# Mega-kernel of two attention and feed-forward layers: moving six weight folds beside the row scatter, a third staging tile for expert weights, and an earlier layer norm

**Trace summary.** The page is one execution under the profiler, slowest core; times in us unless marked ns, Lnnn a source line. Parts: engine busy times, 40 slices in busy tenths (PEclk is TensorE's granted clock), DMA queues, the critical chain, the costliest instruction groups (busy, mean ns, idle before and its releaser), DMA issues. The chain is left out here.

```text
span 1866.4 us, 28904 instructions
## 1 busy us (share of the span) xinstructions
PE 1685.9 (90%) x10260; PEld 837.4 (45%) x10261; DVE 1075.2 (58%) x2338; ACT 697.6 (37%) x1412; POOL 477.6 (26%) x538
## 2 busy tenths in 40 slices
PE   5599999499999547999999999999799999999999
PEld 2344444166566313444444444444344444444444
DVE  6888885122222247778888887777574333334332
ACT  5334433122222226666666666666331111111000
POOL 3010111577777414234223322222000000000000
PEclk7599999799999868999999999999999999999999
DMA  6353550545545450001000000000211000000001
GB/s 197 100 171 108 173 186 29 197 164 184 170 159 179 147 180 24 1 12 32 4 1 24 24 1 1 1 1 1 84 53 36 33 15 32 23 1 1 1 34 57
DMA packets 68426, 132.61 MB, mean 71 GB/s; under 512 B 15184, under 2 KB 25808, under 8 KB 66768
## 3 DMA queue, kind: packets, MB, share of 16 engines
q1 hardware_dynamic: 52976, 80.12, 12.9%
q0 software_dynamic: 11616, 43.52, 7.1%
q10 hardware_dynamic: 3712, 7.34, 1.1%
HBM read 88.75 MB, written 42.21 MB: 70 GB/s over the span
## 5 line engine op out<-in xcount | busy, mean ns | idle before, releaser
L1903 POOL TENSOR_SCALAR p<-p,rinv 128x512 f32<-128x512 f32 x256 | 184.7, 734 | 435.5 <-DVE rinv L2116 435.5
L2046 ACT ACTIVATE p<-psS,nmx 128x512 f32<-128x512 f32 x256 | 173.8, 683 | 137.2 <-DVE nmx L2120 137.1
L2125 DVE TENSOR_TENSOR pT<-psT,pT 128x512 f16<-128x512 f32 x256 | 174.7, 683 | 49.4 <-ACT pT L2039 49.3
L1606 ACT ACTIVATE f_silu<-f_psG 128x512 f32<-128x512 f32 x64 | 38.2, 597 | 398.1 <-PE f_psU L155 398.0
L1655 DVE SCALAR_TENSOR_TENSOR f_silu<-f_psU,f_silu 128x512 f32<-128x512 f32 x64 | 44.3, 691 | 218.2 <-ACT f_silu L1606 218.2
L2039 ACT ACTIVATE pT<-psT 128x512 f16<-128x512 f32 x256 | 138.9, 594 | 82.4 <-PE psT L1946 80.0
L2120 DVE TENSOR_REDUCE nmx<-psS 128x1 f32<-128x512 f32 x256 | 163.7, 681 | 3.9 <-PE psS L1932 1.9
L1919 PE MATMUL psQK<-xT_later,wqc 128*128 128x512 f16 x384 | 97.9, 393 | 14.6 <-DVE K L2101 14.6
L1932 PE MATMUL psS<-K,Q 64*128 64x512 f16 x768 | 106.4, 383 | 1.0 <-ACT p L2046 1.0
L1946 PE MATMUL psT<-ident,p 64*128 64x64 f32 x2048 | 91.9, 230 | 16.0 <-DVE pT L2125 16.0
L153 PE MATMUL f_psG<-xT_later,f_w 128*128 128x512 f16 x256 | 98.0, 383 | 9.0 <-DVE xT_later L133 9.0
(11 more groups left out here) (314 smaller groups left out, 3584.1 us busy)
## 6 DMA issues: line engine op xcount, KB each, us to landing
e_raw<-in_w_e POOLq DMA_DIRECT2D x19, 768.0 KB, 4.6
f_raw<-in_w SPq DMA_DIRECT2D x12, 1024.0 KB, 4.8
expert_inputs<-zeros SPq DMA_DIRECT2D x8, 1280.0 KB, 6.0
e_x<-expert_inputs SPq DMA_DIRECT2D x39, 256.0 KB, 3.0
expert_outputs<-e_y SPq DMA_DIRECT2D x39, 256.0 KB, 2.0
x<-in_x SPq DMA_DIRECT2D x4, 1024.0 KB, 7.1
r_wo<-in_woT SPq DMA_DIRECT2D x16, 256.0 KB, 3.2
r_wq<-in_wq SPq DMA_DIRECT2D x16, 256.0 KB, 3.0
```

The source lines that it names most:

```text
L1903: nc.gpsimd.tensor_scalar(p32[n % 2][h][:, :], p32[n % 2][h][:, :], rinv[:, n % 2, h:h + 1], 1.0, ALU.mult, ALU.mult).then_inc(s_norm, 1)
L2046: nc.scalar.activation(p32[i][h][:, :], psS[h][:, :], ACT.Exp, bias=nmx[:, i, h:h + 1], accum_out=rsum[:, i, h:h + 1]).then_inc(s_exp, 1)
L2125: nc.vector.tensor_tensor(half_of(n, part, 1), turned_half(part), half_of(n, part, 0), ALU.subtract).then_inc(s_tlo, 1)
```

**Starting point.**

- device time, median of 3: 1862.2 us (1860.63 to 1864.72)
- the profiled execution: 1868.14 us, span 1866.4 us
- PE busy: 1685.9 us (90%)
- DVE busy: 1075.2 us (58%)
- ACT busy: 697.6 us (37%)
- GpSimd (POOL) busy: 477.6 us (26%)
- DMA: 132.61 MB, mean 71 GB/s

**Reference program.**

```python
x = x + L0_xattn(ctx_512, layernorm(x))   # sparse mask of the top 30% of each row of sim = Q K^T; A blended with the normed x
x = x + L0_ffn(layernorm(x))              # 8 experts, top 2 by router, plus one shared expert
x = x + L1_xattn(layernorm(x), ctx_512)   # 16 heads; folded weights, softmax
x = x + L1_ffn(layernorm(x))              # hidden size 2048, silu(gate) * up

# the part of L1_xattn whose weights are folded per head ahead of time:
q_hk  = (hidden_q @ Wq.T).reshape(b, s, H, K)
q_big = einsum('bshk,hkq->bshq', q_hk, w_kc_q)
q_r   = einsum('bshq,hqr->bhsr', q_big, W_qr)
k_r   = einsum('bld,hdr->bhlr', kv_rope, W_kr)
...
ctx_lat = einsum('bhsd,hkd->bshk', ctx_c, w_kc_kv)
out   = ctx_lat.reshape(b, s, H * K) @ Wo.T
```

**Change tried.**

- The 16 heads are no longer folded four to a step: `HEADS` gives four to step 0, two each to steps 1 to 3, and six to the tail after the steps, where they stand between PE's last shared-expert products, beside the scatter. There a fold waits for `s_place`.
- The zeroing of the scatter's target is issued in heads 4 to 7, two stores each, instead of one store each in heads 6 to 13.
- The expert weights have three staging tiles instead of two, all three filled in the first stage; the rope part of GpSimd's program has one output tile instead of two.
- In the combine stage the norm is done tile by tile instead of over all four tiles. Loads of attention weights move from ACT's queue in the attention stage to SP's queue, the first of them into the combine stage.
- The norm of batch 0 for the last feed-forward is done within the attention of the last batch, and the feed-forward's first weights are loaded there, into parts of xT no longer read and one tile.

```diff
--- before.py
+++ after.py
...
@@ -250,6 +251,9 @@
 
     T = B * NT
     MIX = 1
+
+    HEADS = [range(0, 4), range(4, 6), range(6, 8), range(8, 10), range(10, H)]
+    STEP = [b for b, hs in enumerate(HEADS) for _ in hs]
 
     def full(p):
         return p - (p > MIX)
...
@@ -434,10 +438,14 @@
                     load_query(h + 1)
                 if hh == 1 and 1 <= b and b + 1 < B:
                     load_x(b + 1, s_x)
-                if h >= 6 and h < 6 + E:
-                    store_zeros(h - 6)
-                if h in (12, 13):
-                    expert_load(sp, e_raw, s_eraw, d["w13_e"], d["w2_e"], h - 12)
+                if 4 <= h < 8:
+                    store_zeros(2 * (h - 4))
+                    store_zeros(2 * (h - 4) + 1)
+                if h == 8:
+                    expert_load(sp, e_raw, s_eraw, d["w13_e"], d["w2_e"], 0)
+                if h == 9:
+                    expert_load(sp, e_raw, s_eraw, d["w13_e"], d["w2_e"], 1)
+                    expert_load(sp, e_raw, s_eraw, d["w13_e"], d["w2_e"], 2)
                 if h + 1 < H:
                     load_kr(h + 1)
             store_pair(H // 2 - 1)
...
@@ -668,9 +680,17 @@
             silu(f, 1)
             for p in range(2, 6):
                 hidden(f, p - 2)
+                if p == 4:
+                    wc_out(HEADS[B][0])
+                    prepared(HEADS[B][0])
                 silu(f, p)
+            wc_out(HEADS[B][1])
             hidden(f, 4)
             hidden(f, 5)
+            prepared(HEADS[B][1])
+            for h in HEADS[B][2:]:
+                wc_out(h)
+                prepared(h)
 
         @block.vector
         def _(v):
...
@@ -1021,9 +1043,15 @@
             for p in range(2, 6):
                 hidden(f, p)
                 hidden_low(f, p - 1)
+                if p == 4:
+                    folded_low(HEADS[B][0])
             hidden_low(f, 5)
+            folded_low(HEADS[B][1])
             for t in range(NT):
                 take(f, t)
+                if t > 0:
+                    folded_low(HEADS[B][1 + t])
+            folded_low(HEADS[B][5])
 
         @block.tensor
         def _(pe):
@@ -1045,9 +1073,13 @@
 
                 pe.wait_ge(s_ra, 64 * (h + 1))
                 upto(pe, s_plo, h)
-                upto(pe, s_s8, h // 4)
-                if h % 4 < 2:
-                    upto(pe, s_lo, 4 * (h // 4))
+                b = STEP[h]
+                if b < B:
+                    upto(pe, s_s8, b)
+                else:
+                    pe.wait_ge(s_place, 1)
+                if h < HEADS[b].start + 2:
+                    upto(pe, s_lo, 4 * b)
                 for t in range(Q3):
                     last = nc.tensor.matmul(psA[:, 0:R], r_kcq[:, t, :], r_qr[:, t, :], start=t == 0, stop=t == Q3 - 1)
                 last.then_inc(s_wcps, 1)
...
@@ -1159,20 +1191,22 @@
             for n in range(NT):
                 similar(0, n)
             for b in range(B):
-                f, h, more = b - 1, 4 * b, b + 1 < B
+                f, hs, more = b - 1, HEADS[b], b + 1 < B
                 scores(f)
                 gate(f, 0)
-                folded(h)
+                folded(hs[0])
                 up(f, 0)
-                folded_query(h)
+                folded_query(hs[0])
                 if more:
                     projected(b + 1, 0)
                     projected(b + 1, 1)
                 gate(f, 1)
                 gate(f, 2)
-                folded(h + 1)
+                if len(hs) == 4:
+                    folded(hs[1])
                 up(f, 2)
-                folded_query(h + 1)
+                if len(hs) == 4:
+                    folded_query(hs[1])
                 if more:
                     similar(b + 1, 0)
                     similar(b + 1, 1)
...
@@ -1209,20 +1245,31 @@
             gate(f, 1)
             pe.wait_ge(s_iota, 1)
             pe.wait_ge(s_hot, 1)
-            pe.wait_ge(s_plo, H)
             chosen = both[:, :, :].rearrange("p t e -> p (t e)")
             nc.tensor.matmul(psA[:, 0:T * E], tri[:, :], chosen, start=True, stop=True)
             nc.tensor.matmul(psA[:, T * E:2 * T * E], ones[:, :], chosen, start=True, stop=True).then_inc(s_cnt, 1)
             for p in range(2, 6):
                 gate(f, p)
+                if p == 3:
+                    folded(HEADS[B][0])
+                if p == 5:
+                    folded(HEADS[B][1])
                 up(f, p)
+                if p == 3:
+                    folded_query(HEADS[B][0])
+                if p == 5:
+                    folded_query(HEADS[B][1])
             for t in range(NT):
                 down(f, t)
+                if t > 0:
+                    folded_query(HEADS[B][1 + t])
+                folded(HEADS[B][2 + t])
+            folded_query(HEADS[B][5])
 
 
 def expert_raw(sc):
-    return ([sc.sb(f"e_raw{i}", [P, KD * HE]) for i in range(2)],
-            [sc.sem(f"e_raw_loaded{i}") for i in range(2)])
+    return ([sc.sb(f"e_raw{i}", [P, KD * HE]) for i in range(3)],
+            [sc.sem(f"e_raw_loaded{i}") for i in range(3)])
 
 
 def expert_piece(m):
@@ -1234,7 +1281,7 @@
 
     e, m = n // 3, n % 3
     src = w13[m, e, :, :, :] if m < 2 else w2[e, :, :, :]
-    sp.dma_start(raw[n % 2][:, :].rearrange("p (k n) -> p k n", k=expert_piece(m)[0]), src).then_inc(s_raw[n % 2], 16)
+    sp.dma_start(raw[n % 3][:, :].rearrange("p (k n) -> p k n", k=expert_piece(m)[0]), src).then_inc(s_raw[n % 3], 16)
 
 
 def stage_experts(nc, keep, d, scratch, raw, s_raw):
...
@@ -1295,8 +1342,8 @@
 
             load(0, 0)
             load(1, 1)
-            for n in range(2, 5):
-                sp.wait_ge(s_wlo, n - 1)
+            for n in range(3, 6):
+                sp.wait_ge(s_wlo, n - 2)
                 expert_load(sp, raw, s_raw, w13, w2, n)
 
             def turn(t, q, r, weights):
...
@@ -1367,25 +1414,23 @@
-                if n >= 2:
-                    pool.wait_ge(s_cst[q], 16 * (n // 2))
+                if n >= 1:
+                    pool.wait_ge(s_cst, 16 * n)
                 nc.gpsimd.tensor_copy(st[:, 0, :], same[q])
                 pool.drain()
                 nc.gpsimd.tensor_tensor(st[:, 1, :], same[q], st[:, 0, :], ALU.subtract).then_inc(s_rot, 1)
                 pool.wait_ge(s_rot, 2 * n + 2)
-                pool.dma_start(scratch.kvs[n, :, :], st[:, :, :].rearrange("p l n -> p (l n)")).then_inc(s_cst[q], 16)
+                pool.dma_start(scratch.kvs[n, :, :], st[:, :, :].rearrange("p l n -> p (l n)")).then_inc(s_cst, 16)
...
...
@@ -1525,7 +1570,8 @@
     HW = NJ * P
     with ExitStack() as ctx:
         sc = Scope(nc, ctx)
-        raw, s_raw = first or ffn_raw(sc, tag, NJ)
+        early, s_early = first
+        raw, s_raw = ffn_raw(sc, tag, NJ)
         wup = [[sc.sb(f"{tag}_w{m}_{par}", [P, 2, KD, HW], FP16) for m in range(2)] for par in range(2)]
         wdn = [sc.sb(f"{tag}_w2_{par}", [P, 2, NJ, D], FP16) for par in range(2)]
         hT = [sc.sb(f"{tag}_hT{par}", [P, NJ, 2, S], FP16) for par in range(2)]
...
@@ -1571,23 +1615,24 @@
                     sp.wait_ge(s_out, 16 * B * NT)
 
             def split_hi(a, g, par, m):
-                a.wait_ge(s_raw[m], 16 * g + 16)
-                nc.scalar.activation(split_dst(par, m)[:, 0, :], raw[m][:, :], ACT.Copy, scale=SC).then_inc(s_whi, 1)
+                if isinstance(g, int) and g == 0:
+                    a.wait_ge(s_early[m], 16)
+                else:
+                    a.wait_ge(s_raw[m], 16 * g)
+                src = early[m] if isinstance(g, int) and g == 0 else raw[m][:, :]
...
...
@@ -1623,15 +1668,10 @@
 
             @block.vector
             def _(v):
-                if norm:
-                    ln.stats(nc, v, 0)
-                    ln.rows(nc, v, 0)
                 for m in range(3):
                     split_lo(v, 0, 0, m)
-                if norm:
-                    ln.lows(nc, v, 0)
-                    ln.stats(nc, v, 1)
-                    ln.rows(nc, v, 1)
+                ln.stats(nc, v, 1)
+                ln.rows(nc, v, 1)
 
                 def take(u, b):
                     for t in range(NT):
...
@@ -1688,12 +1728,12 @@
                 def up(u, g, par, b):
                     if b == 0:
                         pe.wait_ge(s_wlo, 3 * g + 2)
-                    if norm and isinstance(g, int) and g == 0:
-                        pe.wait_ge(ln.s_lo, 4 * b + 4)
+                    if norm and isinstance(g, int) and g == 0 and b > 0:
+                        pe.wait_ge(ln.s_lo, 4 * b)
                     for j in range(NJ):
                         n = u * NJ + j
                         q = (b * NJ + j) % 2
-                        if norm and isinstance(n, int) and n == 2:
+                        if norm and isinstance(n, int) and n == 3:
                             ln.transposes(nc, pe, 1)
                         if not (isinstance(n, int) and n < 2):
                             pe.wait_ge(s_h32, n - 1)
...
@@ -1732,8 +1772,6 @@
```

(143 more changed lines are left out.)

107 lines of the change are left out of this document (57 added, 50 removed).

**Forecast.** PE was taken to bound the folds in steps 1 to 3, chains of waits the scatter, combine and later stage starts. Terms: -12 + 15 - 4 - 16 - 4 = -21 us, so 1841 us; range 1828 to 1854 us.

**After the run.** New time over old: 0.9955, so close to no change.

The kernel after takes 1855.8 us (median of 17 runs, 1853.97 to 1862.97); the kernel before, beside it on the same chip, 1864.3 us (17 runs). The ratio is 0.9955, with a 95% interval of 0.9946 to 0.9963: 8.5 us faster by the medians, where 21 us were forecast, and outside the range of 1828 to 1854 us.

What follows compares the result with a forecast made beforehand.

Steps and rivals of the forecast that it cites:

- Two heads fewer in each of three steps: Steps 1 to 3: removes 17 us of PE work; with DVE also dense, counted as 4 us per step, 12 us saved.
- The tail, 15 us longer: First stage's tail: six heads need 17 us of PE, chained, with 12 to 15 us to hide in; ends 15 us later.
- strongest way to a slower kernel: Tail: loads slowed by scatter traffic stretch the chain to 12 us a head, steps give nothing; 1872 us (slower overall: 0.05).
- The experts' start, 4 us: Start of the experts' stage: the 4.55 us wait for the third weight piece goes, counted as 4 us saved.
- Combine stage, 1 us shorter: Combine stage: tile-wise norm saves some 4 us, the earlier load competes with the gather by about 3 us.
- ACT's issues, 15 us: Attention start: ACT's 14.9 us in its own DMA issues before the first K goes, as SP issues them.
- Last feed-forward, 4 us net: Last feed-forward: PE's 9.0 us wait for normed rows goes; its transposes inside the busy attention cost about 5 us.

**Why the prediction was wrong.**

**What failed.** The forecast was 21 us faster; the kernel after is 8.5 us faster (1855.8 against 1864.3 us). The forecast added up gains and losses by stretch. One step failed in its sign: the combine stage was to get 1 us shorter and got 3.9 us longer. Two terms were mis-sized: two heads fewer in each of three steps were to give 12 us and gave 6.5 us, and the tail of the first stage was to get 15 us longer and got 17.8 us longer. The side-by-side timing splits the whole: with the heads left in the steps the kernel is 16.7 us faster than before, where the forecast had 24 us for everything but the heads; moving the heads costs 8.6 us, where the forecast had 3 us.

**What made the kernel faster.** The main cause is that the loads of the attention weights left ACT's queue. With them put back alone, the kernel stands at 1.0039 of the kernel before (1868.7 against 1861.9 us on one chip), where the kernel after stands at 0.9955: the loads' place is worth 0.84% or about 16 us, 12 to 20 us by the two intervals. In the traces, from the combine stage's start to the first K, it is 11.3 us. Eight DMA issues held ACT for 13.9 us before it could make the first K; with SP issuing them, the stretch from the attention stage's first issue to the first K fell from 13.9 to 1.2 us. The Trainium skill, DMA: Bandwidth & Descriptors, section "Issuing engines are not separate DMA queues", says that the DMAs share the same engines whichever engine starts them, and that spreading the issue saves only the initiating sequencer's time. The trace agrees that this time is what was saved, but here it was 13.9 us for eight issues, beside 19.0 us to the landing of the largest load, where the page calls it usually small beside the DMA. The second gain, 10.4 us from the last feed-forward's start to its first product (16.9 to 6.5 us), stands where weights and normed rows are now prepared during attention; 2.7 us of it are lost again in the rest of that stage. It was read from the traces and not isolated by a run.

**What ate the gain.** The move of six heads beside the scatter costs more than it gives. With only the heads put back, the kernel took 1847.4 us against 1856.1 us on the same chip. Moved beside the scatter, they make the steps 9.8 us shorter and the tail 19.2 us longer.

Point by point:

- *Two heads fewer in each of three steps, worth 12 us.* Mis-sized: the traces of before and after show 6.5 us. The heads' own part is 9.8 us. The kernel with four heads in each step but the new placing of the zeroing and the expert loads has steps of 213.7 and 214.1 us in its two traces, 3 us longer than before (210.7 us). The forecast did not price that part. What makes it longer is only argued: in step 1, which holds all eight zeroing stores in that kernel, the DMA share rises from 0.41 to 0.67 and the step from 72.8 to 74.7 us; step 3 has 1.3 us more at a granted clock of 0.93 instead of 0.95. No run spread the zeroing again. PE's own saving was mis-sized too: the forecast took 2.9 us a head, 17 us in all, from three durations added up that overlap in the trace (one group of products starts at 92.53 us and lasts 0.78 us, the next starts at 93.15 us), while PE's busy time in the steps falls by 11.3 us, 1.9 us a head, at a mean granted clock 0.01 to 0.03 lower in each step. And the steps shrink by 6.5 us only: waits of PE for DVE's counts (one of 5.1 us in step 3) and masks (one of 3.0 us in step 2) stand in the new trace and not in the old one.
- *The tail, 15 us longer.* The mechanism was right and the size was 17.8 us, 19.2 us in the traces of the side-by-side timing. From the last step's end to the end of PE's last product it is 88.3 us instead of about 59 us: with six heads PE's work ends some 30 us later, of which 12 us were hidden beside the scatter (in the kernel before, PE's last product ended at 346.0 us and the last scatter issue began at 358.3 us). The forecast had 17 us of PE for them. The last heads stand one behind the other, and two of them waited 2.4 us each until ACT and DVE had read the one before. PE also waited 4.4 us once for a head's weights, at a DMA share of 0.95, and ran part of the tail at a lowered clock (0.66 from 340 to 350 us). The forecast named the loads slowed by the scatter, 12 us a head, as its strongest way to a slower kernel: the last three heads did start 11.1 and 10.4 us apart, with the shared expert's products between them. How much of this is the loads and how much the clock no run separates. The last scatter issue at 351.8 us was then 23 us ahead of the experts' start at 375.0 us.
- *The experts' start, 4 us.* Right: the 4.55 us wait for the third weight piece is gone, and the first expert product comes 8.2 us after the stage's start instead of 12.5 us, 8.2 to 8.3 us in every trace with three staging tiles. The whole stretch is 2.9 us shorter in this pair of traces, but it varies by 5 us from trace to trace.
- *Combine stage, 1 us shorter (4 us from the tile-wise norm less 3 us of contention).* This step failed in its sign: the stage went from 25.4 to 29.3 us. With the norm put back to all tiles, so that the early weight load stands alone, it took 27.9 us; with the early load taken out, so that the tile-wise norm stands alone, 27.9 us as well. Against the 25.4 us before, each alone adds 2.5 us and both together 3.9 us. The forecast gave no working for either term: its 3 us for the load are near the measured 2.5 us, its 4 us saved by the norm stand against 2.5 us lost. To save time, the norm of a tile would have to hide behind the gather of the next. But DVE does the adds, statistics and norm of each tile itself, 4.26 us a tile, and the rows arrive faster than that: in the kernel with the norm over all tiles the adds start every 2.2 us (651.7, 653.9, 656.1 and 658.2 us), and without the early load the last three tiles' adds follow each other without a wait, 4.88 us for three. The work was shifted along the busy engine, with more waits and drains, not off it.
- *ACT's issues, 15 us.* Right in kind, and 12.7 us in size.
- *Last feed-forward, 4 us net (9 us less waiting, 5 us more in the attention).* Right in the total, less so in its parts: 10.4 us less to the first product, 3.3 us more in the attention (0.8 to 3.3 us by the other traces) and 2.7 us more in the rest, 4.4 us net. PE's wait at the start is not gone but 7.5 us instead of 9.0 us, now for the split of the weights, and it starts earlier because the norm and its transposes no longer stand there. In the rest, which was forecast at nothing, PE has a new wait of 2.2 us for the norm of the second batch, which now stands behind the splits on DVE.

The sum of the forecast was -21 us, of which -5.2 us showed in the traces. The steps (5.5 us), the combine stage (4.9 us), the tail (2.8 us) and the issues (2.3 us) make up 15.5 us of the difference of 15.8 us, all towards a smaller gain.

**How much fits beside the scatter.** With two heads in the tail the kernel took 1847.1 us, its tail was 77.2 us (77.0 us with none), and the step that gave them away was 2.8 us shorter. PE's last product was read 8 us before the scatter's last issue, and PE ran at full granted clock until then. Between two and six the limit was not searched.

**What to carry to other kernels.**

Work moved beside a transfer is free only while its whole chain, the last result's read-out and store included, ends before the transfer does; count it as a chain of dependent tiles and not as busy time of one engine. Look at who issues DMAs at a stage's start: a compute engine on the critical path that issues eight of them is late by the sum of the issues, and a single one can be most of the sum (9.4 of 13.9 us here). Cutting an operation into tiles gains nothing by overlap when the engine that does the tiles is the one that everything waits for.

**What was not expected of the hardware.**

A DMA issue can hold its engine much longer than its usual time. Of the eight loads of attention weights issued by ACT, the first two, of 1.5 and 4 MB, took 0.40 and 0.56 us to issue. The first of the six 256 KB issues, right behind the 4 MB one, took 9.40 us, and the other five about 0.65 us each. In the kernel after, on SP's queue and again right behind the 4 MB one, the first of the six took 5.69 us. That the 4 MB load ahead of it is the reason was not tested.
